# Attention tiles in threes, token loads inside the operator stage, and a reordered field transpose

**Profiler page.** How to read it: one execution, slowest core, us unless ns; L and a number is a source line. 1 busy time by engine, 2 the same in 40 slices (tenths; PEclk the granted TensorE clock), 3 DMA queues, 4 the chain that set the end, 5 groups by cost and what they waited for, 6 DMA issues and landing times. The chain is left out here.

```text
span 1551.2 us, 45239 instructions
## 1 busy us (share of the span) xinstructions
PE 1369.2 (88%) x20004; PEld 551.4 (36%) x20004; DVE 992.8 (64%) x1251; ACT 646.6 (42%) x835; POOL 279.8 (18%) x397
## 2 busy tenths in 40 slices
PE   2959989989899898898878609999999999999998
PEld 1614334334243342342422105343343433333332
DVE  2438887888888887887669744542743637337563
ACT  0224445444354454453444414434434444444533
POOL 3624406135053151250500000000000000000000
PEclk9969999999999999998988859999999999999999
DMA  5543545646456465464541032001001010000000
GB/s 87 147 107 90 163 100 158 146 130 188 96 150 162 102 170 116 131 192 91 156 100 12 8 83 63 1 2 29 1 2 28 2 29 1 1 1 1 14 8 21
DMA packets 115757, 119.93 MB, mean 77 GB/s; under 512 B 69880, under 2 KB 99768, under 8 KB 114284
## 3 DMA queue, kind: packets, MB, share of 16 engines
q1 hardware_dynamic: 100204, 79.28, 21.3%
q0 software_dynamic: 15360, 37.77, 8.9%
HBM read 75.96 MB, written 35.80 MB: 72 GB/s over the span
## 5 line engine op out<-in xcount | busy, mean ns | idle before, releaser
L433 ACT ACTIVATE r<-ps 128x2048 f32<-128x2048 f32 x128 | 240.4, 1878 | 289.4 <-PE ps L755 289.0
L554 DVE STREAM_TRANSPOSE rt<-r 128x2048 f32<-128x2048 f32 x128 | 291.6, 2279 | 3.9 <-ACT r L433 2.9
L1369 ACT ACTIVATE e<-ps_tok 128x512 f32<-128x512 f32 x336 | 182.5, 595 | 259.9 <-PE ps_tok L1438 259.9
L1438 PE MATMUL ps_tok<-ft 64*128 64x512 f32 x672 | 190.3, 641 | 0.9 <-DVE ft L1081 0.9
L1454 PE MATMUL ps_tok<-e,f 128*64 128x512 f32 x672 | 181.0, 617 | 0.0
L569 DVE STREAM_TRANSPOSE field<-ps 128x1024 f32<-128x1024 f32 x128 | 157.9, 1233 | 25.7 <-PE ps L744 24.6
L755 PE MATMUL ps<-field,tab 24*64 24x512 f32 x2048 | 152.6, 652 | 21.1 <-ACT r L433 15.7
L1116 DVE STREAM_TRANSPOSE turned_e<-e 128x1024 f32<-128x1024 f32 x120 | 142.7, 1225 | 36.1 <-ACT e L1369 35.6
L744 PE MATMUL ps<-zt,tab 48*64 48x192 f32 x2048 | 115.9, 342 | 33.0 <-DVE field L569 18.3
L783 PE MATMUL ps<-rt,gsel 128*32 128x512 f32 x1024 | 133.8, 642 | 6.6 <-DVE qacc L563 3.2
L372 POOL TENSOR_SCALAR wch<-wch,tab 128x384 f32<-128x384 f32 x96 | 120.8, 1258 | 73.5 <-DMA wch<-in_fwt 51.5
(11 more groups left out here) (196 smaller groups left out, 1172.0 us busy)
## 6 DMA issues: line engine op xcount, KB each, us to landing
wch<-in_fwt POOLq DMA_DIRECT2D x96, 192.0 KB, 3.1
wch<-in_fwt POOLq DMA_DIRECT2D x192, 96.0 KB, 3.3
modes_scratch<-zo SPq DMA_DIRECT2D x96, 192.0 KB, 3.2
rs<-new_modes_scratch SPq DMA_DIRECT2D x72, 192.0 KB
new_modes_scratch<-rr SPq DMA_DIRECT2D x24, 432.0 KB
zt<-modes_scratch SPq DMA_DIRECT2D x16, 576.0 KB, 8.7
fi<-f SPq DMA_DIRECT2D x80, 64.0 KB, 2.0
zt<-modes_scratch SPq DMA_DIRECT2D x16, 288.0 KB
```

The lines of the kernel that those rows point to most:

```text
L433: nc.scalar.activation(r[:, n % 2, :, :], ps[:, 0:4, :], ACT.Relu).then_inc(r_ok, 1)
L554: v.transpose(rt[:, n % 3, :, :], r[:, n % 2, :, :]).then_inc(rt_ok, 1)
L1369: nc.scalar.activation(e[:, n % 6, 512 * h:512 * h + 512], ps[:, (2 * n + h) % 3, :], ACT.Exp).then_inc(exp_ok, 1)
L1438: mm(ps[:, (2 * n + h) % 3, :], ft[rows, j * P:j * P + P], ft[rows, i0:i0 + 512], start=True, stop=True).then_inc(s_mm, 1)
```

**Timings so far.**

| what | value |
|---|---|
| measured, median of 3 | 1556.71 us |
| the profiled execution's own time | 1553.21 us |
| its span in the trace | 1551.2 us |
| PE busy over the span | 1369.2 us (88%) |
| DVE busy | 992.8 us (64%) |
| ACT busy | 646.6 us (42%) |
| mean granted TensorE clock | 0.959 |
| PE busy, 950 to 980 us and 980 to 1010 us | 30.00 of 30 us each, clock 1.00 |
| PE busy, 1250 to 1300 us | 50.00 of 50 us; DVE 20.16, ACT 21.83 |
| PE busy, 890 to 920 us | 0.00 of 30 us |
| last operator result written (DVE) | starts at 889.98 us |
| first token load issued | 903.75 us |
| first turn of `f` on PE | 927.92 us |
| first score matmul | 941.66 us |

**Task.**

```python
for i in range(4):                                 # operator layers
    x1 = fourier_layer(h, fw[i])                   # rfft2, 12x12 modes mixed, irfft2
    x1 = relu(conv1x1(x1, w1_w[i], w1_b[i]))
    h = h + conv1x1(x1, w2_w[i], w2_b[i])
h = squeeze(conv1x1(relu(conv1x1(h, q1_w, q1_b)), q2_w, q2_b))   # (64, 64, 64)
h = concatenate([h, txt], axis=1)                  # (64, 96, 64): 6144 tokens of 64

f = l2norm(layernorm(h).reshape(6144, 64))
attn = softmax(f @ f.T)
h = h + l2norm(0.8 * f + 0.2 * (attn @ f))

x = layernorm(h)                                   # experts: top 2 of 8
h = h + sum_over_top2(w_e * (relu(x @ W1[e] + b1[e]) @ W2[e] + b2[e]))
```

**Patch.**

- Attention: the scores of three tiles go to six banks (4, 5, 6, 0, 1, 2), then the three tiles are mixed, and then come the scores of the next three. Only in threes that end a group of eight off the diagonal do the next scores stand before the third mixing, with the turned products (banks 4 to 7) behind it.
- Hand-over: the token array and the identity are kept across both stages. The operator block itself loads them: text and identity early, three quarters of the tokens while the last unit is worked on, the last quarter at its end. The last unit's 16 stores are shared by the queues of SP and ACT. Small constants move partly to GpSimd's queue.
- Front of the token stage: the first 16 columns are normalized first, and four turns precede the first scores; the other eight turns stand after the threes 1 and 3.
- Operator: in seven pairs of the last layer DVE transposes the next field before the sums, the transpose of `r` and the addition to `q`.
- Tail: attention's chunk NC-2 is read out later.

```diff
@@ operator, SP queue
-            for unit in range(UNITS):
+            sp.wait_ge(mix_mm, MODES * PHASES)
+            sp.dma_start(idt[:, :], A["table"][:, T_ID:T_ID + P]).then_inc(tok_ld, 16)
+            sp.dma_start(tf[1:P:2, 16 * D:], A["txt"].rearrange("b s d -> b (s d)")).then_inc(tok_ld, 16)
+            for unit in range(UNITS - 1):
                 sp.wait_ge(h_ev, unit + 1)
                 for s in range(4):
+                    h_store(sp, unit, s, h_st[0])
+            sp.wait_ge(h_st[0], 16 * 16 * (UNITS - 1))
+            tok_load(0, B * (UNITS - 1) // UNITS)
+            sp.wait_ge(h_ev, UNITS)
+            for s in range(2):
+                h_store(sp, UNITS - 1, s, h_st[1])
+            for stored in h_st[1:]:
+                sp.wait_ge(stored, 16 * 8)
+            tok_load(B * (UNITS - 1) // UNITS, B)
+            sp.wait_ge(tok_ld, 16 * 6)
@@ operator, scalar
             head(UNITS - 1)
+            act.wait_ge(h_ev, UNITS)
+            for s in range(2, 4):
+                h_store(act, UNITS - 1, s, h_st[2])
@@ operator, vector
+                early = FULL < pair < FULL + PHASE
+                if early:
+                    field_evac(2 * pair + 2)
                 if now:
                     modes_add(now[1])
...
-                if pair + 1 < PAIRS * L:
+                if pair + 1 < PAIRS * L and not early:
                     field_evac(2 * pair + 2)
@@ tokens, vector
+            mean(FIRST_T)
+            center(FIRST_T)
+            mean(slice(16, 32))
+            variance(FIRST_T, 1)
+            scale(FIRST_T, 1)
+            scaled(FIRST_T)
+            mean(slice(32, NT))
+            center(REST)
             v.tensor_tensor(stack[:, :], idt[:, 0:D], idt[:, D:2 * D], ALU.add)
+            ones(FIRST_T, 4)
+            variance(REST, 2)
+            scale(REST, 2)
+            for c in range(2, NC):
+                scaled(slice(8 * c, 8 * c + 8))
@@ tokens, scalar
+            squares(1, FIRST_T)
+            root(1, slice(1, 3), FIRST_T)
+            for i in range(4):
+                turned_f(i)
+            squares(2, REST)
...
+                if n == 6 or n == 12:
+                    for i in range(4):
+                        turned_f(2 * (n // 3) + i)
@@ tokens, tensor
             def scores(n):
+                if n % 3 < 2 and blocks_done[0]:
+                    pe.wait_ge(acc_ok, blocks_done[0])
                 for h in range(2):
-                    if 2 * n + h >= 3:
-                        pe.wait_ge(exp_ok, 2 * n + h - 2)
+                    if n >= 3:
+                        pe.wait_ge(exp_ok, 2 * n + h - 5)
-                    mm(ps[:, (2 * n + h) % 3, :], ft[rows, j * P:j * P + P], ft[rows, i0:i0 + 512], start=True, stop=True
+                    mm(ps[:, S_BANKS[n % 3][h], :], ft[rows, j * P:j * P + P], ft[rows, i0:i0 + 512], start=True, stop=True
@@ tokens, tensor, the order
-            scores(0)
-            for n in range(len(TILES)):
-                if n + 1 < len(TILES):
-                    scores(n + 1)
-                if n >= 1 and n - 1 in ENDS:
-                    turn(ENDS.index(n - 1))
-                mix(n)
-                if n - 1 in LASTS:
-                    mix_across(LASTS.index(n - 1))
+            scores_of(0)
+            for t in range(THREES):
+                if t in BLOCKS:
+                    mix(3 * t)
+                    mix(3 * t + 1)
+                    scores_of(t + 1)
+                    mix(3 * t + 2)
+                    mix_across(BLOCKS.index(t))
+                else:
+                    for n in range(3 * t, 3 * t + 3):
+                        mix(n)
+                    mixes_done(t)
+                    scores_of(t + 1)
```

More of the change, by code:

```diff
@@ L217, in operator_stage @@
         r_st = [sem("r_st0"), sem("r_st1")]
-        q_act, h_mm, h_ev, h_st = (sem(n) for n in ("q_act", "h_mm", "h_ev", "h_st"))
+        q_act, h_mm, h_ev, tok_ld = (sem(n) for n in ("q_act", "h_mm", "h_ev", "tok_ld"))
+        h_st = [sem("h_st"), sem("h_st_last"), sem("h_st_act")]
         N_CONST = 10 + 4 + 2 + 4 * 3
@@ L223, in operator_stage, with h_store @@
         block = ctx.enter_context(nc.Block())
+        hv = h_d.rearrange("b (p xo) (yh yl) -> yh p xo b yl", xo=8, yh=2)
+        def h_store(eng, unit, s, stored):
+            for v in range(2):
+                for yh in range(2):
+                    row, b0 = 32 * s + 16 * v + 8 * yh, 16 * unit + 8 * v + 2 * s
+                    eng.dma_start(hv[yh, :, :, b0:b0 + 2, :],
+                                  hs[row:row + 8, unit, 0:512].rearrange("p (xo b yl) -> p xo b yl", xo=8, b=2)
+                                  ).then_inc(stored, 16)
         def spectral_at(pair):
@@ L340, in _, with tok_load @@
                 zt_load(phase, 1, 0, 48)
-            hv = h_d.rearrange("b (p xo) (yh yl) -> yh p xo b yl", xo=8, yh=2)
-            for unit in range(UNITS):
+            tf = kept[:, 0:NT * D]
+            sp.wait_ge(mix_mm, MODES * PHASES)
+            sp.dma_start(idt[:, :], A["table"][:, T_ID:T_ID + P]).then_inc(tok_ld, 16)
+            sp.dma_start(tf[1:P:2, 16 * D:], A["txt"].rearrange("b s d -> b (s d)")).then_inc(tok_ld, 16)
+            def tok_load(b0, b1):
+                sp.dma_start(tf[2 * b0:2 * b1:2, :], h_d[b0:b1, 0:NT, :].rearrange("b x y -> b (x y)")).then_inc(tok_ld, 16)
+                sp.dma_start(tf[2 * b0 + 1:2 * b1:2, 0:16 * D], h_d[b0:b1, NT:S, :].rearrange("b x y -> b (x y)")
+                             ).then_inc(tok_ld, 16)
+            for unit in range(UNITS - 1):
                 sp.wait_ge(h_ev, unit + 1)
                 for s in range(4):
[L346 to L352, removed]
+                    h_store(sp, unit, s, h_st[0])
[8 more added lines that the diff above has]
+            sp.wait_ge(tok_ld, 16 * 6)
         @block.gpsimd
@@ L880, in _, with token_stage @@
             head(UNITS - 1)
-def token_stage(nc, A, h_d, out):
+def token_stage(nc, A, out, kept, idt):
     with ExitStack() as ctx:
@@ L893, in token_stage @@
         NG = NT // 4
-        HALVES = slice(0, NT // 2), slice(NT // 2, NT)
+        FIRST_T, REST = slice(0, 16), slice(16, NT)
         NC = NT // 8
@@ L897, in token_stage @@
         LATE = slice(NT - 16, NT)
-        tok = sb("tok", [P, NT, D])
-        f = sb("f", [P, NT, D])
-        att = sb("att", [P, NT, D])
+        tok, f, att = (kept[:, NT * D * i:NT * D * i + NT * D].rearrange("p (t d) -> p t d", d=D) for i in range(3))
         tmp = sb("tmp", [P, NT, D])
@@ L917, in token_stage @@
         mixw = sb("mixw", [P, 4, NT])
-        idt = sb("idt", [P, P])
         w1 = sb("w1", [P, E, HID])
@@ L950, in token_stage @@
         LASTS = [TILES.index((ci, 8 * cj + 7)) for ci, cj in GROUPS]
-        TAIL = ENDS[NC - 2] + 1
+        THREES = len(TILES) // 3
+        BLOCKS = [last // 3 for last in LASTS]
+        S_BANKS = (4, 5), (6, 0), (1, 2)
         def across(n):
@@ L987, in _ @@
         def _(sp):
[L988 to L994, removed]
-            for r in range(2):
[L996 to L1003, removed]
-            sp.dma_start(sel32[:, :], A["table"][0:64, T_SEL:T_END]).then_inc(small, 16)
[L1005 to L1010, removed]
+            for r in range(2):
+                sp.dma_start(w1[64 * r:64 * r + D - 1, :, :], A["ew1"].rearrange("e c h -> c e h")[0:D - 1]).then_inc(small, 16)
+            sp.dma_start(sel32[:, :], A["table"][0:64, T_SEL:T_END]).then_inc(small, 16)
             for ci in range(NC - 1):
+                if ci != 1:
+                    sp.wait_ge(ones_ok, 1 + ci // 2)
                 if ci >= 2:
@@ L1017, in _ @@
                                      ).then_inc(fi_ld[ci % 2], 16)
+                if ci == 0:
+                    sp.dma_start(w2[:, :, :], A["ew2"].rearrange("e h c -> h e c")).then_inc(small, 16)
+                    sp.dma_start(bgb[:, 0, :], A["bg"]).then_inc(small, 16)
+                    sp.dma_start(bgb[:, 1, :], A["bias"]).then_inc(small, 16)
             ov = out.rearrange("b (r t) d -> (b r) (t d)", r=2)
@@ L1036, in _ @@
             g.memset(b2d[:, :, :], 0.0).then_inc(zeroed, 1)
+            pool.wait_ge(zeroed, 1)
+            for r in range(2):
+                rows = slice(64 * r, 64 * r + D - 1)
+                ew1 = A["ew1"].rearrange("e c h -> c e h")
+                pool.dma_start(w1[64 * r + D - 1:64 * r + D, :, :], A["eb1"].rearrange("h e -> e h")[None, :, :],
+                               allow_slow_non_contiguous=True).then_inc(spread_ld, 16)
+                pool.dma_start(w1d[rows, :, :], ew1[D - 1:D].broadcast_to([D - 1, E, HID])).then_inc(spread_ld, 16)
+                pool.dma_start(wg2[rows, r, :], A["wg"][0:D - 1]).then_inc(spread_ld, 16)
+                pool.dma_start(wgd[rows, r, :], A["wg"][D - 1:D].broadcast_to([D - 1, E])).then_inc(spread_ld, 16)
+            for i in range(8):
+                pool.dma_start(b2d[8 * i:8 * i + 8, i, :], A["eb2"]).then_inc(spread_ld, 16)
         @block.vector
```

(150 more changed lines are left out.)

17 lines of the change are left out of this document (6 added, 11 removed).

**Effect.** Faster: a run takes 3.3% less time than it did.

The kernel with the change takes 1504.14 us (median of 4 runs, 1499.17 to 1506.15) against 1555.78 us before: the ratio is 0.9666, with a 95% interval of 0.9627 to 0.9705, so some 52 us are gone. The profiled execution took 1499.17 us, its span is 1497.3 us.

The account below looks back on a forecast made before the run. The order of TensorE's own work was taken to set attention's time. Attention 31 us less, hand-over 9, normalizing a third first 6, field 1: 47 us less from 1556.7, predicted as 1511 us, range 1496 to 1530.

Parts of the forecast that it names:

- A run of groups of one shape costs less: Attention, TensorE: gathering three tiles' groups by shape takes 5.5 us in place of 6.2, 39 us less over 56 threes.
- No score ahead: Attention: the third tile's exponentials are ready about 4.5 us after scores began, TensorE reaches its mixing at 4.55; just fits.
- The strongest way to end slower: Attention: TensorE waits 1.8 us at every three for all its exponentials, 62 us more less 15: 1603 us; slower, chance 0.02.
- New stalls on VectorE: Attention's product groups: VectorE's transposes and sum, about 11 us and up to 5 more, cause 6 us of new stalls.
- the fifteen split threes: Attention: fifteen of the 56 threes are split around the turned products, which gives back about 2 us.
- The hand-over: Between first token load and first VectorE work lie 9.7 us; earlier loads and split stores remove about 9 us.
- A third normalized first: Front of the token stage: scores start some 15 us earlier, eight of twelve turns come back later; 6 us net.
- The field in front of the sums: Operator's last layer: transposing the next field before the sums on VectorE saves 1 us.

**Why the prediction was right, and where it was off.**

**The outcome and its main cause.** I forecast 47 us less, 1511 us, with a range of 1496 to 1530 (taken from 1556.7 us, 47 less is 1510; I wrote 1511); measured were 1504.14 against 1555.78 us (ratio 0.9666, interval 0.9627 to 0.9705). The main cause is that TensorE changes its array's shape far less often in attention. With tiles alternated again, but with the six banks and the lead of three tiles kept, the kernel took 1530.18 us, 26 us more than with the whole change: half of the 52 us gained. Some 6 us of what attention lost in that run were waits for VectorE's sum, a side effect of the order; the other 27 us in its profile are the alternation itself.

**A run of groups of one shape costs less: right.** The step said that an alternation costs 0.15 us beside a mixing group (64 of the array's columns) and 0.20 beside a score group (64 of its rows), read from one place before the change where a mixing group stood before work of its own shape and took 0.86 us, so that three tiles would cost 5.5 us in place of 6.2. The profile after shows 2.78 + 2.73 = 5.51 us. TensorE was never idle before, and 29 us could be taken from it all the same: what the profile lists as busy held the changes of shape. At a change the weight loads stop for 0.8 us and start again only with the new group's first matmul, while inside a run they go ahead of it; how much of the price is that, and how much something else, is open. The Trainium skill's page "TensorEngine Tiling (Array Packing)", section "Key Properties", says that changing the tiling mode drains TensorE; by that rule the alternation has a price even where everything is ready, and the trace agrees that it has one: 2.06 us for each alternated tile with its inputs far ahead, 1.84 us for one in a run of three.

**No score ahead: right that it costs nothing.** The step held that the third tile's exponentials would be ready at 4.5 us, when PE gets to them at 4.55. Measured, the third tile's exponentials end 4.2 us after the scores began, its mixing starts at 4.6 us, and in steady attention TensorE shows no gap. Only the very first mixing waited, 1.45 us. The strongest way to end slower, 1.8 us of waiting at every three, did not come: it needed all exponentials of a three before the first mixing, while each mixing waits only for its own tile, and the scores of the three cover the first.

**New stalls on VectorE: right in size.** I took 6 us. TensorE lost 3.6 us in one wait for transposes, 1.4 us in the product group behind it (granted clock 0.85 from 1170 to 1180 us) and 1.6 us in two waits for a copied result: 6.6 us. With the 1.45 us at the start that is 8, and 39 us for the changes of shape less 2 for the fifteen split threes less 8 is 29: attention as a whole lost 28.7 us, where I had said 31.

**The hand-over: right in its sum, off in its parts.** I said 9 us from early loads and split stores; the stretch from the last operator result to the first work on tokens fell from 23.5 to 12.9 us, 10.5 us less. With the stores back on one queue it took 17.3 us, with the token loads alone put late 14.7, with all loads put late 16.6. So the split of the stores over two queues is the largest single piece (4.3 us), and the early loads, which look like the point of it, bring 3.7 us. The other 2.5 us are not explained, and none of these pieces can be told apart in the time of the whole kernel.

**A third normalized first: right in its sum, by two misses that cancel.** Scores starting 15 us earlier after the first token work, less the eight turns that come back later (9 us by the difference), was to be 6 us. They started only 13.2 us earlier, and the eight turns cost only 7.2 us, 3.59 for each four: 6.0 us.

**The field in front of the sums: the term that was mis-sized.** I gave it 1 us. The kernel before with this part alone was 17 us faster (1538.1 against 1554.79 us, ratio 0.9891), of which 9.8 us lie in the last layer, where the edit acts: from the second Relu of its first pair to its last Relu 158.4 us before, 148.6 with this part alone, 146.3 with the whole change, and 156.6 with the whole change less this part. The mechanism is an order on VectorE that I had not followed. Two lines of VectorE, and TensorE's answer (start us, us, engine, line, operation, tiles, in brackets the idle time before and its releaser), in the whole change with the field put back behind the sum:

```profile
800.88 0.69 DVE L589 TENSOR_TENSOR qacc<-ps,qacc 128x512 f32<-128x512 f32 x1 [5.75 <-PE ps L812]
801.49 1.24 DVE L595 STREAM_TRANSPOSE field<-ps 128x1024 f32<-128x1024 f32 x1
802.78 0.88 PE L773 MATMUL ps<-zt,tab 48*64 48x192 f32 x16 [1.97 <-DVE field L595]
```

VectorE idles 5.75 us for TensorE's products before its sum; only then comes the field's transpose, and TensorE waits 1.97 us for that. With the field in front the transpose fits into that idle time:

```profile
791.12 1.21 DVE L595 STREAM_TRANSPOSE field<-ps 128x1024 f32<-128x1024 f32 x1
792.25 2.27 DVE L580 STREAM_TRANSPOSE rt<-r 128x2048 f32<-128x2048 f32 x1
...
798.21 0.88 PE L773 MATMUL ps<-zt,tab 48*64 48x192 f32 x16
```

There TensorE's gap is gone, and so is part of a slower clock: over 790 to 830 us the granted clock was 0.66, 0.81, 0.67 and 0.84 in the four slices of 10 us before the change, 0.73, 0.93, 0.75 and 0.91 in the whole change with only this part undone, and 0.83, 0.83, 1.00 and 1.00 with all of it. How much of the 10 us is the wait and how much the clock was not separated. The pairs of that phase that also mix modes are as long as before (most 13.16 us); the gain lies in the pairs without that work. The stretch from the last mixing pair to where both kernels keep the same pace again took 46.5 us before (789.88 to 836.41), 38.0 after, 38.3 with this part alone and 43.5 with only this part undone; Another 4.6 us went at the layer's start, and the pairs between took 1.0 us longer.

**What stays open.** In the timed runs the parts do not add up: the kernel with the field in front alone was 17 us faster, but taking it out of the whole change cost only 1 us (1505.11 us), though the last layer itself was 10 us longer there. The ratios to before of these two kernels, 0.9688 (0.9634 to 0.9741) and 0.9666 (0.9627 to 0.9705), are too wide to rule out 10 us. The layers in front of it, whose code is the same in all kernels, took between 612 and 627 us in eight profiles, and such shifts hide a part's value. Whether they belong to the kernel's build or to chance is not settled. Against the 47 us that I forecast, the two profiles lie 53.9 us apart: 8.8 us up to the last operator result where I had 1 (12.1 less in the last layer, 3.9 more in the untouched ones), 10.5 in the hand-over where I had 9, 6.0 in front of the scores as forecast, and 28.7 in attention where I had 31.

**What to carry to other kernels.**

A TensorE that is busy in every microsecond can still be reordered for time: read the cost of a group from start to start, once beside its own shape and once beside another, and if the two differ, gather groups of one shape as far as PSUM banks allow (here 0.7 us of every 6.2). When an engine waits in order for a result, look at what stands behind that wait and whether another engine needs it; moving a transpose of 1.2 us in front of such a wait, in seven pairs, took 10 us out of the layer, a part of it through the granted clock. Where many small stores end a stage, count their issues: splitting 16 of them over two queues was worth more in the hand-over (4.3 us) than loading three quarters of the data early (1.7 us).

**What was unexpected of the hardware.**

- The same untouched code differs by several microseconds between profiles, at few places. Of the 95 steps from one Relu to the next in the first three layers, 64 agree within 0.05 us in all eight profiles, and 17 differ by 1 us or more; the largest took 12.11 us in one profile and 7.86 in four. In the slow one TensorE stood still for 2.5 us among its products of `zt`, a tile that a DMA fetches from scratch there; that the load was late is likely, not shown. Another step from a Relu to the next took 9.0 us in one profile and 6.6 us in the seven others; in that one the DMA engines' share was listed as 1.04 in the 4 us in which it began, and the granted clock 0.74 at its end.
- A change of array shape adds 0.15 us to a mixing group and 0.20 us to a score group of about 0.86 us, and the profile counts it as busy time of TensorE.
